# Three buffers for keys and values, copies ahead of squares, and all edge weights on VectorE, in the second gather stage of a graph network

### Which function is being tuned?

```python
# messages along edges (dst sorted), summed per destination
src = node_in[edge_src]                                   # a gathered row of 256 per edge
h = silu(edge_len_emb @ fc_w1 / sqrt(10)) * SILU_NORM
messages = msg_ang(src, edge_attr_4) * (h @ fc_w2 / 8)    # 4 weights per edge
agg = segment_sum(messages, edge_dst) / 4
# linear attention without softmax, on the same rows
q, k, v = split(x @ Wqkv.T)                               # 8 heads of 64
k, v = inst_norm(k), inst_norm(v)                         # (t - mean) * rsqrt(var + eps), per head
dots = einsum('bhnd,bhne->bhde', k, v)
out = einsum('bhnd,bhde->bhne', q, dots) / n              # then @ Wout + bout
```

### What does the change do?

1. Keys and values of a node tile get three buffers in place of two. The third lies in a tile that is otherwise used only after the attention part; the load of the output bias into that tile is put after the last products.
2. ScalarE first copies keys and values out of PSUM and then squares them from the copies in SBUF. Before, each bank was squared from PSUM, then copied. The wait for the squares' sums of the tile before stands now between copies and squares, and the wait for products is for those of three tiles before, no longer two.
3. The attention tiles start two steps earlier, and projections, squares, sums, roots, scaling and products have two steps more of lag. The turning of a tile and the copy of the turned tile keep their lags.
4. VectorE weighs both one-hots of a group in one instruction of twice the width. ScalarE's four instructions for the second one are gone.

```diff
--- before.py
+++ after.py
@@ -2222,6 +2222,11 @@
                                    hot[:, j, :].unsqueeze(1).broadcast_to([P, 4, w]),
                                    weights[:, j, :].unsqueeze(2).broadcast_to([P, 4, w]), ALU.mult)
 
+        def weighted_pair(e, to, hot, weights, w):
+            return e.tensor_tensor(to[:, :, 0:4 * w].rearrange("p j (k w) -> p j k w", k=4),
+                                   hot.unsqueeze(2).broadcast_to([P, 2, 4, w]),
+                                   weights.unsqueeze(3).broadcast_to([P, 2, 4, w]), ALU.mult)
+
         def edge_sums(e, bank, rows, hotw, w=WIN, at=0):
 
             for c in range(DC):
@@ -2474,12 +2479,15 @@
             x3 = half[0:TN, (2 * XI + XB) * D:(2 * XI + XB + XR) * D].rearrange("p (u f) -> p u f", u=XR)
             f3 = ph.sb("f3", [TN, FR, D])
             f3T = ph.sb("f3T", [P, FR, DC, TN])
+            spare = f3[:, :, :].rearrange("p u n -> p (u n)")
+            values = [v1[:, 0, :], v1[:, 1, :], spare[:, 0:INNER]]
+            keys = [k1[:, 0, :], k1[:, 1, :], spare[:, INNER:2 * INNER]]
+            VB = len(values)
 
             s_in, s_w, s_c, s_p, s_z, s_m, s_f, s_wb, s_wz, s_wd = (
                 ph.sem(n) for n in ("in", "w", "c", "p", "z", "m", "f", "wb", "wz", "wd"))
             landed = ph.landing("got", GB, 2)
             ready = ph.steps("ready", "hot", "hotw")
-            ready1 = ph.steps("ready1", "hotw")
             e_in = ph.sem("emb")
             eturn = ph.steps("eturn", "turn")
             ecopy = ph.steps("ecopy", "embT")
@@ -2496,7 +2504,7 @@
             k_in, k_out = ph.landing("k", 2), ph.landing("kT", 2)
             kcopy = ph.steps("kcopy", "T")
             proj = ph.steps("proj", "k", "v")
-            squares = ph.steps("squares", "k", "raw", "v", "copy")
+            squares = ph.steps("squares", "raw", "copy", "k", "v")
             sizes = ph.steps("sizes", "sum", "mean", "prod")
             kroot = ph.steps("kroot", "root")
             inverse = ph.steps("inverse", "inv")
@@ -2525,8 +2533,8 @@
             CHUNKS = [RAD[NV * n + NV - 1] for n in range(NCH - 1)]
             for n in range(1, NCH):
                 assert CHUNKS[n - 1] + 12 <= FIRST + P // 2 * n - HP1 + 1
-            KV = [COUNT[-1] + 5 + 13 * i // 4 for i in range(NT)]
-            MIX = [KV[-1] + 16]
+            KV = [COUNT[-1] + 3 + 13 * i // 4 for i in range(NT)]
+            MIX = [KV[-1] + 18]
             P9 = []
             for b in range(NT):
                 P9.append(max(FIRST + CLOSES[b] // 2 - HP1 + LEAD + 1, P9[-1] + 3 if b else MIX[0] + 3))
@@ -2600,8 +2608,11 @@
                         e.dma_start(wo[:, :, :], chunked(A["L1_mix_WoutT"])).then_inc(s_c, 16)
                         e.dma_start(wq[:, :, :], chunked(A["L1_mix_Wq"])).then_inc(s_c, 16)
 
+                    def load_bout(i):
+                        dots.wait(e, NT - 1, "dots")
+                        e.dma_start(f3[:, 0, :], A["L1_mix_bout"].partition_broadcast(TN)).then_inc(s_in, 16)
+
                     def load_rest(i):
-                        e.dma_start(f3[:, 0, :], A["L1_mix_bout"].partition_broadcast(TN)).then_inc(s_c, 16)
                         e.dma_start(rwt[:, :, :], chunked(A["L1_ffn_Wr"])).then_inc(s_head, 16)
                         e.dma_start(br[:, :], A["L1_ffn_br"].rearrange("(a n) -> a n", a=1)).then_inc(s_head, 16)
 
@@ -2628,7 +2639,7 @@
                     def store_f3T(i):
                         copied.wait(e, i, "c1")
                         t_out.start(e.dma_start(f3T_d[i], f3T[:, i % FR, :, :].rearrange("p c n -> p (c n)")), i % FR)
-                    timeline(LAST_STEP, (CHUNKS[:-1], [(lambda i: load_emb(i + 2), 2)]), (KV, [(store_kT, 5), (load_kv, 0)]), ([FIRST], [(load_rest, 0)]), ([KV[-1]], [(load_mix, 5)]),
+                    timeline(LAST_STEP, (CHUNKS[:-1], [(lambda i: load_emb(i + 2), 2)]), (KV, [(store_kT, 5), (load_kv, 0)]), ([FIRST], [(load_rest, 0)]), ([KV[-1]], [(load_bout, 17), (load_mix, 5)]),
                              (P9, [(load, 0), (store_x3, 7)]), (F3, [(store_f3, 1), (store_f3T, 7)]))
                 @block.gpsimd
                 def _(e):
@@ -2664,13 +2675,14 @@
                         blank.done(ins, "zero")
 
                     def square(i):
+                        dots.wait(e, i - VB, "dots")
+                        for bank, to, name, copy in ((KB, keys[i % VB], "k", "raw"), (V, values[i % VB], "v", "copy")):
+                            proj.wait(e, i, name)
+                            squares.done(e.activation(to, ps[0:TN, bank, :], ACT.Copy), copy)
                         sizes.wait(e, i - 1, "sum")
-                        dots.wait(e, i - 2, "dots")
-                        for q, bank, to, name, copy in ((0, KB, k1, "k", "raw"), (H1, V, v1, "v", "copy")):
-                            proj.wait(e, i, name)
-                            squares.done(e.activation(sq[:, q:q + H1, :].rearrange("p h d -> p (h d)"), ps[0:TN, bank, :],
-                                                      ACT.Square), name)
-                            squares.done(e.activation(to[:, i % 2, :], ps[0:TN, bank, :], ACT.Copy), copy)
+                        for q, to, name, copy in ((0, keys[i % VB], "k", "raw"), (H1, values[i % VB], "v", "copy")):
+                            squares.wait(e, i, copy)
+                            squares.done(e.activation(sq[:, q:q + H1, :].rearrange("p h d -> p (h d)"), to, ACT.Square), name)
 
                     def roots(i):
                         sizes.wait(e, i, "prod")
@@ -2691,18 +2703,6 @@
                                                      accum_out=fsum[:, c, i:i + 1]), f"c{c}")
                     e.activation(table, iota[0:TN, 0:1].unsqueeze(2).unsqueeze(3).broadcast_to(table.shape), ACT.Copy)
 
-                    def weigh(i):
-                        g = i + HP1
-                        u, n, k = i % HR, g // (P // 2), 2 * g % P + 1
-                        ready.wait(e, i, "hot")
-                        scaled.wait(e, n - 1, "wr")
-                        summed.wait(e, i - HR, "sums")
-                        w = WINS[g]
-                        for m in range(4):
-                            ins = e.activation(hotw[:, u, 1, m * w:(m + 1) * w], hot[:, u, 1, 0:w], ACT.Copy,
-                                               scale=chunk(n)[:, k, m:m + 1])
-                        ready1.done(ins, "hotw")
-
                     def copy_emb(i):
                         eturn.wait(e, i, "turn")
                         hidden.wait(e, i - 2, "hid")
@@ -2714,8 +2714,8 @@
                         silu.done(e.activation(hs[:, i % 2, :, :],
                                                ps[:, 7, 0:UU * C1].rearrange("p (u c) -> p u c", u=UU),
                                                ACT.Silu, scale=K1 ** -0.5), "silu")
-                    timeline(LAST_STEP, (GROUPS, [(weigh, 3)]), (RAD, [(do_silu, 7), (copy_emb, 3)]), (ZERO, [(zero, 0)]),
-                             (KV, [(square, 8), (roots, 11)]), (PAIRS, [(deviations, 10)]), (F3, [(copy, 5)]))
+                    timeline(LAST_STEP, (RAD, [(do_silu, 7), (copy_emb, 3)]), (ZERO, [(zero, 0)]),
+                             (KV, [(square, 10), (roots, 13)]), (PAIRS, [(deviations, 10)]), (F3, [(copy, 5)]))
 
                 @block.vector
                 def _(e):
@@ -2808,7 +2808,7 @@
                         ready.wait(e, i, "hot")
                         n, k = g // (P // 2), 2 * g % P
                         scaled.wait(e, n - 1, "wr")
-                        ready.done(weighted(e, hotw[:, u, :, :], hot[:, u, :, 0:w], chunk(n)[:, k:k + 2, :], 0, w), "hotw")
+                        ready.done(weighted_pair(e, hotw[:, u, :, :], hot[:, u, :, 0:w], chunk(n)[:, k:k + 2, :], w), "hotw")
 
                     def radial(i):
                         if i == 0:
@@ -2828,7 +2828,7 @@
                     def scale_weights(i):
                         n = i + 1
                         rturn.wait(e, i, "T")
-                        ready1.wait(e, P // 2 * (n - 1) - HP1 - 1, "hotw")
+                        ready.wait(e, P // 2 * (n - 1) - HP1 - 1, "hotw")
                         k = min(P, NTILE - n * P)
                         scaled.done(e.tensor_tensor(wr[:, n % 2, 0:k, :], wts[:, n * P:n * P + k, :],
                                                     ps[:, 2, 0:k].unsqueeze(2).broadcast_to([P, k, 4]), ALU.mult), "wr")
@@ -2879,7 +2879,7 @@
                         inverse.done(e.reciprocal(rs[:, u, :], rs[:, u, :]), "inv")
                         inverse.wait(e, i, "inv")
                         squares.wait(e, i, "raw")
-                        heads = k1[:, u, :].rearrange("p (h d) -> p h d", h=H1)
+                        heads = keys[i % VB].rearrange("p (h d) -> p h d", h=H1)
                         kn.done(e.tensor_tensor(heads, heads,
                                                 rs[:, u, :].unsqueeze(2).broadcast_to([TN, H1, HD1]), ALU.mult), "k")
 
```

(11 more changed lines are left out.)

### What does the profiler show before the change?

How to read it: one execution, slowest core, us unless ns; L and a number is a source line. 1 busy time by engine, 2 the same in 40 slices (tenths; PEclk the granted TensorE clock), 3 DMA queues, 4 the chain that set the end, 5 groups by cost and what they waited for, 6 DMA issues and landing times. The chain is left out here.

```text
span 2903.4 us, 54301 instructions
## 1 busy us (share of the span) xinstructions
PE 2611.4 (90%) x15515; PEld 2214.8 (76%) x15515; DVE 1818.5 (63%) x5496; ACT 1414.8 (49%) x3910; POOL 1857.6 (64%) x1958
## 2 busy tenths in 40 slices
PE   2999999999998999699968899998998888879998
PEld 2778887888897888588866666666687777769997
DVE  7933333788775567545557656666677877645555
ACT  5022222354332555255556478687777866422221
POOL 5877777777775355356657776766677777623433
PEclk9999999999999999799989999999999999989999
DMA  8354446777774776345554444444456665532222
GB/s 237 88 143 146 145 143 183 240 233 235 251 242 137 218 240 197 110 140 163 161 154 120 132 131 128 122 111 122 123 153 195 189 186 159 164 107 78 83 77 65
DMA packets 269039, 453.82 MB, mean 156 GB/s; under 512 B 74642, under 2 KB 194173, under 8 KB 267670
## 3 DMA queue, kind: packets, MB, share of 16 engines
q1 hardware_dynamic: 184386, 232.20, 26.6%
q0 software_dynamic: 77376, 211.49, 25.1%
q10 hardware_dynamic: 7006, 6.97, 0.8%
HBM read 338.67 MB, written 111.83 MB: 155 GB/s over the span
## 5 line engine op out<-in xcount | busy, mean ns | idle before, releaser
L2644 POOL DMA_INDIRECT g_got<-xm_d,idx x750 | 740.6, 987 | 284.2 <-issue 214.0
L921 POOL DMA_INDIRECT g_got<-xn_d,idx x654 | 653.7, 999 | 215.3 <-issue 202.5
L2233 PE MATMUL ps<-g_hotw,g_got 128*128 128x96 f32 (+11 forms) x3000 | 408.2, 285 | 71.3 <-DMA g_got<-xm_d,idx 51.9
L2233 PEld LDWEIGHTS ps<-g_hotw,g_got 128*128 128x128 f32 x3000 | 381.1, 195 | 115.5 <-DMA g_got<-xm_d,idx 64.7
L1305 PEld LDWEIGHTS ps<-g_hot,g_got 128*128 128x128 f32 x2616 | 326.5, 194 | 53.7 <-DMA g_got<-xn_d,idx 28.6
L1305 PE MATMUL ps<-g_hot,g_got 128*128 128x120 f32 (+4 forms) x2616 | 335.5, 277 | 23.2 <-DMA g_got<-xn_d,idx 19.5
L2702 ACT ACTIVATE g_hotw<-g_hot,g_wr 128x16 f32<-128x16 f32 (+8 forms) x1308 | 298.3, 309 | 25.1 <-DVE g_hot L632 22.0
L1112 DVE TENSOR_TENSOR g_ring<-g_ring,ps 128x40 f32 (+8 forms) x327 | 68.8, 210 | 252.0 <-PE ps L1305 239.1
L2117 POOL DMA_INDIRECT z_d<-p_yj,p_to x108 | 128.4, 1189 | 138.9 <-DVE p_to L2153 119.3
L3011 PE MATMUL ps<-g_half 128*125 128x512 f32 x400 | 185.1, 606 | 32.9 <-ACT g_half L2673 32.8
L1723 PE MATMUL ps<-gin_hid 128*125 128x256 f32 x800 | 191.6, 386 | 8.8 <-ACT gin_hid L1676 8.8
(11 more groups left out here) (427 smaller groups left out, 5336.2 us busy)
## 6 DMA issues: line engine op xcount, KB each, us to landing
h_d<-gin_hid SPq DMA_DIRECT2D x23, 1000.0 KB
gin_hid<-h_d SPq DMA_DIRECT2D x23, 1000.0 KB, 5.9
job_in<-jobs_d SPq DMA_DIRECT2D x54, 258.0 KB, 3.0
g_got<-xm_d,idx POOLq DMA_INDIRECT x750
p_z<-z_d SPq DMA_DIRECT2D x49, 224.0 KB
g_got<-xn_d,idx POOLq DMA_INDIRECT x654
q_d<-g_qo SPq DMA_DIRECT2D x25, 250.0 KB, 3.0
g_wqkv<-q_d SPq DMA_DIRECT2D x25, 250.0 KB, 10.7
```

The lines of the kernel that those rows point to most:

```text
L921: landed.start(e.indirect_dma_start(got[:, k % (2 * GB), :], None, xn_d[0:N, :], bass.IndirectOffsetOnAxis(ap=idx[:, HT + k:HT + k + 1], a ...
L2233: mm = e.matmul(to, rows[j][:, c * P:(c + 1) * P], hotw[:, j, c * w:4 * w].unsqueeze(1).broadcast_to([P, r, n]), start=(j == 0), stop=(j = ...
L2644: landed.start(e.indirect_dma_start(got[:, 2 * (n % GB) + j, :], None, xm_d[0:N, :], bass.IndirectOffsetOnAxis(ap=idx[:, at:at + 1], axis= ...
```

### How fast was the old version?

| | value |
|---|---|
| time before, median of 3 runs (lowest to highest) | 2907.66 us (2905.71 to 2908.91) |
| the profiled execution's own time | 2905.03 us |
| its span | 2903.4 us |
| TensorE busy over the span | 2611.4 us (90%) |
| VectorE, ScalarE, GpSimd busy over the span | 1818.5, 1414.8, 1857.6 us |
| the stage's gathers | 750, from 1520 to 2533 us |
| the attention tiles' projections | 1630 to 2103 us |
| TensorE busy from 1630 to 2110 us (480 us) | 442.7 us |
| ScalarE, VectorE busy from 1630 to 2110 us | 364.0, 296.7 us |
| TensorE, VectorE busy from 2110 to 2320 us (210 us) | 188.3, 164.2 us |

### What happened to the run time?

The kernel now needs 1.4% less time.

The changed kernel takes 2867.69 us (median of 6 runs, 2862.33 to 2871.82), the kernel before 2906.68 us on the same chip (6 runs, 2904.62 to 2910.40). The ratio is 0.9863, with a 95% interval of 0.985 to 0.9876: 39.0 us less. The profiled execution of the changed kernel took 2873.56 us, and its span is 2871.9 us; it is one of the longer ones, and its second gather stage begins at 1526.5 us instead of 1520.4.

A forecast was written before the change was run, and what follows sets the result against it. TensorE was taken to set the pace from 1630 to 2110 us, and the gathers from 2110 us on. Taking 27 us off 2907.7 and adding nothing for VectorE gave 2881 us, range 2868 to 2899.

The forecast's parts named there:

- TensorE sets the pace of the attention stretch: From 1630 to 2110 us, attention tiles beside gathers: TensorE busy 442.7 of 480 us and setting the pace.
- its wait for ScalarE's copy: From 1630 to 2110 us: 32.8 of TensorE's 37 idle us stand before projections, released by ScalarE's copy in 37 of 50 tiles.
- this wait hangs on the products of two tiles before: Attention stretch: ScalarE's squares start only once those products are done; it idles 103.3 us before them.
- the gathers could follow: From 1630 to 2110 us: GpSimd's 338 gathers need 420 of 480 us, so can follow a TensorE that takes 453.
- VectorE had room: From 1630 to 2110 us: added weighing, some 15 us, fits within 106.7 us of VectorE's waiting for ScalarE's root.
- the forecast 40: VectorE's added work from weighing at double width: some 15 us in the first stretch and 25 later.
- about 27 of the 32.8 us go: From 1630 to 2110 us: about 27 us of TensorE's 32.8 us wait before the projections disappear.
- I put nothing of this on the path: Attention stretch and later part: VectorE's added weighing, some 15 and 25 us, adds nothing to the kernel's time.
- the strongest way to end slower: Later part: VectorE makes one-hots late, its 25 us more come out in full, about 2920 us; chance of slower 0.06.
- Squares ahead of copies: Attention stretch: with copies first, both banks are free after two copies instead of four instructions of 0.6 us; no separate size.
- ScalarE's relief from weighing: Attention stretch: ScalarE also loses its weighing of one-hots, counted within the gain of about 27 us; no separate size.

### Why was the prediction right in kind and too small?

**The cause.** The main cause of the 39 us is the third buffer for keys and values. With nothing else changed the kernel took 2860.8 us against 2907.8 on the same chip; with the earlier start and the longer lags but two buffers it took 2910.3. One tile of the kernel before shows what it removes. Timeline of that kernel from 1917.5 to 1923.5 us, cut to the lines that matter (start, duration, engine, line, idle time before it in brackets): L3020 are the products of values and keys, L2671 and L2673 ScalarE's squares and copies, L3011 the next projections.

```profile
1919.72 1.03 PE L2994 MATMUL ps<-g_w1b,g_embT 80*128 80x512 f32 x2
...
1920.59 1.06 PE L3020 MATMUL ps<-g_half 125*128 125x128 f32 x8
...
1921.73 0.60 ACT L2671 ACTIVATE g_half<-ps 125x512 f32<-125x512 f32 x1 [2.32 <-issue]
1922.22 0.59 ACT L2673 ACTIVATE g_half<-ps 125x512 f32<-125x512 f32 x1
1922.70 0.60 ACT L2671 ACTIVATE g_half<-ps 125x512 f32<-125x512 f32 x1
...
1922.93 0.29 PEld L3011 LDWEIGHTS ps<-g_half 128*125 128x125 f32 x2 [1.48 <-issue]
1922.96 1.09 PE L3011 MATMUL ps<-g_half 128*125 128x512 f32 x2 [1.32 <-ACT g_half L2673]
```

ScalarE has idled for 2.32 us with a projected tile waiting in PSUM, because the buffer that it has to write is still read by the products of two tiles before. The profile names no releaser for this wait ("issue"), but the times do: those products end at 1921.65, and it starts at 1921.73. In 33 of the 42 tiles that run while the edges' groups 60 to 195 are summed, it starts under 0.1 us after the end of these products. And the next thing on TensorE's own list are the projections, which need the PSUM bank that ScalarE is only now emptying. So TensorE waits for ScalarE, which has waited for TensorE. In the list of steps that all engines follow, products (14 steps after their tile's start) and the projections of three tiles later (3 times 3.25, plus 5, is 14.75) are less than a step apart. A third buffer makes ScalarE wait for products that lie a whole tile period, 3.25 steps, further back. The lags moved products and projections alike and left them as close, which is why they did nothing.

**Point by point.** The attention stretch is measured here between the first sum matmuls of groups 60 and 195, where the attention tiles run at their steady pace. That TensorE sets the pace of the attention stretch, that its wait for ScalarE's copy is what can be removed, and that this wait hangs on the products of two tiles before, was right: with the third buffer alone TensorE is busy in 361.9 of 361.9 us. That the gathers could follow was right: GpSimd's wait for buffers from 1630 to 2110 us fell from 60.4 to 11.6 us, and it never held TensorE there. It was close, since the 270 gathers of the stretch need some 347 of its 360.7 us. That VectorE had room was right in that stretch, but not for the reason given. The prediction took the room from VectorE's wait for ScalarE's root, 106.7 us; that wait fell to 24.2 us with the change, and to 24.7 us already with the third buffer alone and the narrow weighing. The room was simply there: VectorE is busy 266.4 of the 360.7 us. Its added work was sized well, 38.1 us over the whole kernel against the forecast 40.

The term that was mis-sized is the gain on TensorE, "about 27 of the 32.8 us go", where 32.8 us is TensorE's idle time ahead of the projections. It measured 46.1 us for groups 60 to 195 alone. I had read the possible gain off TensorE's idle time, 37 us in 480, and had not said why any of it would stay. In the stretch before, idle time was 33.6 us (406.8 less 373.2), all of it went, and TensorE's shown busy time fell by 12.5 us besides (373.2 to 360.7). The products of values and keys (L3020) show why. TensorE by line in the stretch before, where one of them is shown with 276 ns:

```profile
L3011 PE MATMUL ps<-g_half 128*125 128x512 f32 x336 | 155.1, 605 | 29.3 <-ACT g_half L2673 29.2
L2233 PE MATMUL ps<-g_hotw,g_got 128*128 128x96 f32 (+7 forms) x1082 | 138.8, 276 | 4.2 <-DVE g_hot L632 2.9 <-DVE g_ring L2852 1.2
L3020 PE MATMUL ps<-g_half 125*128 125x128 f32 x336 | 44.9, 276 | 0.0
```

But in a full stream the next one starts 113 ns after it (336 products took 38.0 us from start to next start in the changed kernel, against 53.9 us before, of which 13.8 us were shown as idle). A matmul that ends ahead of a wait shows its whole 276 ns as busy, of which some 163 ns would have overlapped the next. The trace has 42 idle gaps over 10 ns in the stretch. Set against the usual distance from start to start of the same matmuls after the change, the ends ahead of these gaps account for 6.9 of the 12.5 us. The first matmul behind each gap starts its successor some 70 ns later than usual, 2.9 us in all. Another 1.6 us is no stall: four projections ran while the granted clock was at 1.2 GHz, for 3.4 us from 2023.9 us on, which the changed kernel's trace does not have in the stretch. The last 1.1 us is spread thinly. The Trainium skill, "TensorE: Matmul & The Clock Gate", section "Step-by-step: what each phase is for", says that the drain of one matmul overlaps the fill of the next, and that a lone one cannot hide it. The trace agrees, with 276 ns shown for one and 113 ns to the next start.

The second error is "I put nothing of this on the path", said of VectorE's weighing, which the change made twice as wide. The late gathers (299 instructions, behind the attention part, where gathers set the pace) went from 978 to 1011 ns each, 9.8 us in all. It did not act by making one-hots late, which the prediction named as the strongest way to end slower: TensorE waited for a one-hot only 2.5 us in all from 2090 to 2510 us. Six traces with the narrow weighing in the late part have means of 971 to 982 ns for these gathers, the two with the wide one 1007 and 1011 ns, and when the changed kernel gave the second weighing back to ScalarE from group 210 on, and changed nothing else, they fell from 302.2 to 290.4 us. So it is shown that moving the weighing stretches the gathers. No run widens VectorE's instruction while ScalarE keeps its four, but the traces point at VectorE: of the late gathers that overlap a weighing on it in time, 17 of 143 lasted over 1.0 us before and 61 of 154 after the change; of those that overlap none, 21 of 156 and 25 of 145. What the two engines contend for is not shown. The Trainium skill, "GPSIMD Engine Reference", section "Key points", says that GpSimd shares its SBUF interfaces with VectorE and contends with VectorE instructions that have two SBUF inputs. The weighing is such an instruction, narrow or wide, and the trace agrees with that in direction.

Two parts that the prediction counted for the gain bring nothing. Squares ahead of copies or behind them: 2862.4 against 2864.1 us. ScalarE's relief from weighing: 360.7 us for the stretch with and without it when the third buffer is there. Alone the relief is worth 11.6 us in the stretch and costs 8.6 us later; that kernel took 2904.9 us against 2910.0.

The sum therefore took off 27 us where the parts are 46.1 less 9.8 us plus 1.1 us of smaller shifts: 37.4 us in the two traces, 39.0 us in the medians. The measured 2867.7 us lies 0.3 us below the stated range of 2868 to 2899. The two errors work against each other, so the first is larger than the miss shows: with the third buffer alone, where the moved weights cost nothing, the kernel took 2860.8 us.

### What carries over to other kernels?

When an engine waits for a second engine that itself waits for the first, look at where both waits' work stands in the first engine's list: the number of buffers decides how far back the awaited work lies, and shifting both by the same lag changes nothing. Read the worth of such a stall on TensorE as more than its idle time, here 46 us for 34 us shown, since a stream that never breaks also overlaps its matmuls (1.6 us of the 46 were the granted clock). And before work is moved onto VectorE beside a stream of gathers by GpSimd, look at which engine sets the pace there: the third buffer alone was as fast as any run with more in it, and the moved weights cost about 8 us of the stage (980.9 against 972.9).

### What did the runs show of the hardware that I had not expected?

GpSimd's indirect DMA instructions lengthened when the weighing moved to VectorE: its instruction there became twice as wide (in the late part a mean of 314 ns became one of 472 ns), and the number of late gathers over 1.0 us rose from 38 to 86 of 299, at an unchanged 305 ns between them. The added long ones are nearly all among those that run beside a weighing (17 before, 61 after). In the attention stretch, where the windows of destinations are narrower, the 270 gathers took 263.9 us with the wide weighing and, with the rest of the change in place, 264.1 us without it: no difference.

A matmul of 128 by 128 in f32 shown as busy for 276 ns starts the next one after 113 ns when nothing is waited for, and one of 512 columns shown with 593 ns after 431 ns. TensorE was shown as busy for 92% of the stretch before, and yet the stretch was cut to 89% of its length: the busy share hid part of what was lost.
